# Twelve of the 64 groups of a graph attention layer summed from a weighted adjacency instead of gathered rows

**Profile.** The page is one execution under the profiler, slowest core; times in us unless marked ns, Lnnn a source line. Parts: engine busy times, 40 slices in busy tenths (PEclk is TensorE's granted clock), DMA queues, the critical chain, the costliest instruction groups (busy, mean ns, idle before and its releaser), DMA issues.

```text
span 2155.7 us, 36563 instructions
## 1 busy us (share of the span) xinstructions
PE 1683.2 (78%) x7315; PEld 1181.9 (55%) x7315; DVE 1355.0 (63%) x7317; ACT 759.7 (35%) x2625; POOL 1585.5 (74%) x1684
## 2 busy tenths in 40 slices
PE   1688887878878778887847887888877778887787
PEld 1466555555655555555535555565555555655565
DVE  7666656655655665565535766676666667666665
ACT  0233433333433333333313433343433343343344
POOL 7567777777777777777557777777777777777774
PEclk7788988888888887888868878888888898788889
DMA  9444444544444444454424444454444444444442
GB/s 221 110 107 124 122 112 109 125 108 108 126 108 108 110 124 108 108 126 108 105 76 110 130 113 113 112 132 112 115 122 119 112 119 125 112 119 124 114 116 57
DMA packets 347018, 249.56 MB, mean 116 GB/s; under 512 B 52704, under 2 KB 319968, under 8 KB 346912
## 3 DMA queue, kind: packets, MB, share of 16 engines
q1 hardware_dynamic: 293664, 138.61, 24.5%
q0 software_dynamic: 53248, 109.98, 21.2%
HBM read 236.66 MB, written 11.79 MB: 115 GB/s over the span
## 4 chain that ended last, share of the span: by engine, by line
POOL 43%; issue 22%; DVE 16%; PE 15%; DMA 3%; DVEq 1%; SPq 1%; POOLq 0%; ACT 0%
POOL planes L369 43%; PE ps_sum L1046 9%; DVE product L706 5%; DVE planes L671 4%; DMA planes<-hidden,src_idx 2%; PE ps_chain L1029 1%; PE ps_sum L1055 1%; DVE score_part L706 1%; PE ps_chain L1021 1%; PE ps_chain L1023 1%; PE ps_chain L1022 1%; DMA src_idx<-src 1%; DVE peak L751 1%; DVE peak_b L748 1%; DVE product L716 0%
## 5 line engine op out<-in xcount | busy, mean ns | idle before, releaser
L1046 PE MATMUL ps_sum<-planes 128*128 128x260 f32 x3328 | 1091.1, 478 | 1.0 <-ACT planes L1182 0.3
L369 POOL DMA_INDIRECT planes<-hidden,src_idx x832 | 789.9, 949 | 278.8 <-issue 250.8
L369 POOL DMA_INDIRECT planes<-features,src_idx x780 | 741.0, 950 | 253.4 <-issue 241.0
L1046 PEld LDWEIGHTS ps_sum<-planes 128*128 128x128 f32 x3328 | 735.0, 237 | 199.8 <-ACT planes L1182 34.9
L706 DVE CUSTOM_DVE_ANT_0 product<-planes,ps_vec 128x256 f32<-128x256 f32 x1664 | 586.9, 416 | 21.3 <-DVE planes L671 13.4
L1182 ACT ACTIVATE planes<-planes,alpha 128x128 f32<-128x128 f32 x1664 | 525.3, 391 | 4.1
L671 DVE TENSOR_SCALAR planes<-column,rel 128x128 f32<-128x128 f32 x1664 | 345.6, 299 | 2.4 <-issue 0.2
L1149 ACT ACTIVATE window_t<-ps_turns 128x128 f32<-128x128 f32 x128 | 35.5, 277 | 883.6 <-PE ps_turns L986 854.5
L748 DVE SCALAR_TENSOR_TENSOR peak_b<-head_pen,ps_chain,peak_a 128x13 f32<-128x13 f32 (+1 forms) x128 | 30.5, 238 | 474.9 <-PE ps_chain L1029 474.9
L1021 PE MATMUL ps_chain<-shift_down,run_fwd 128*1 128x128 f32 x256 | 53.1, 292 | 255.6 <-DVE run_bwd L730 255.6
L1021 PEld LDWEIGHTS ps_chain<-shift_down,run_fwd 128*1 128x1 f32 x256 | 10.9, 81 | 293.5 <-DVE run_bwd L730 293.5
(11 more groups left out here) (158 smaller groups left out, 1544.9 us busy)
## 6 DMA issues: line engine op xcount, KB each, us to landing
planes<-edge_attr SPq DMA_DIRECT2D x128, 832.0 KB
planes<-hidden,src_idx POOLq DMA_INDIRECT x832
planes<-features,src_idx POOLq DMA_INDIRECT x780
hidden<-result SPq DMA_DIRECT2D x64, 64.5 KB
window<-x SPq DMA_DIRECT2D x64, 64.0 KB
window<-hidden SPq DMA_DIRECT2D x64, 64.0 KB
residual<-x SPq DMA_DIRECT2D x64, 64.0 KB
out<-result SPq DMA_DIRECT2D x64, 64.0 KB
```

Source lines behind the costliest of these rows:

```text
L369: nc.gpsimd.indirect_dma_start(planes[:, X_OF[slot], t, 0:width], None, what[0:N, :], bass.IndirectOffsetOnAxis(ap=src_idx[:, slot, t:t + ...
L1046: ins = T.matmul(ps_sum[b][:, 0:S_COLS], planes[:, HOT_OF[slot], t, 0:D], added_of(slot, t), start=t == 0, stop=alone and t == K - 1)
```

**Starting point.**

- time, median of 3: 2163.61 us (2161.86 to 2164.11)
- profiled execution: 2157.63 us, span 2155.7 us
- TensorE matmul busy: 1683.2 us (78%)
- VectorE busy: 1355.0 us (63%)
- ScalarE busy: 759.7 us (35%)
- GpSimd busy: 1585.5 us (74%)
- mean granted TensorE clock: 0.844
- chain of waits: GpSimd 43%, issue 22%, VectorE 16%, TensorE 15%

**Task.**

```python
for l in range(W.shape[0]):
    hh = h @ W[l]
    rh = r_h @ Wr[l]
    hs = hh[src]
    e = hs @ a[:d] + (hh @ a[d:2 * d])[dst] + rh @ a[2 * d:]
    e = jnp.where(e > 0, e, NEG_SLOPE * e)
    alpha = _segment_softmax(e, dst, n)
    msg = alpha[:, None] * (hs + rh)
    agg = jax.ops.segment_sum(msg, dst, num_segments=n)
    h = jax.nn.relu(agg + hh @ Loop[l])
x = _layernorm(x + h)
```

**Modification.** With 64 groups there are now 13 turns of four gathered groups (52 in all), and the first 12 groups of a layer become dense ones (GD), one for each turn, worked on over three turns: scored in one, built and summed in the next, closed in the one after. Of a dense group no rows are gathered. VectorE picks the sources' scores out of products of a one-hot with the node table's score column. For each of its 13 tiles TensorE multiplies a weighted one-hot of the source row with a one-hot of (block, step) to give a tile of the adjacency, 588 columns, and ScalarE copies it from PSUM to SBUF. 49 products of the node table with 156 columns of that adjacency, one for each block of 128 nodes, then sum it. The node table is loaded to SBUF again for the second layer. `BUILDS` says at which place of which slot tiles are built, `SUMMED` where the 49 products stand: in slots 2 and 3, at the places after the group's own sums ("summed", "end"), none at "features" and "rows", which lie between those sums. Smaller parts: masks in bf16, `product` two deep instead of four, `window` two deep instead of four.

```diff
-JUNK = 4
+JUNK = 2
+SPAN = 12
+COLS = K * SPAN
+HALF = COLS // 2
+def split(groups):
+    turns = (groups + RING + 1) // (RING + 1)
+    return turns, groups - RING * turns
...
+        Z_PARTS = ((0, 7), (7, K))
+        BUILDS = {0: {"rows": (0, 1), "summed": (2, 3), "end": (4,)},
+                  1: {"features": (5, 6), "rows": (7, 8), "summed": (9, 10), "end": (11, 12)}}
+        SUMMED = {2: {"features": (0, 0), "rows": (0, 0), "summed": (0, 12), "end": (12, 24)},
+                  3: {"features": (24, 24), "rows": (24, 24), "summed": (24, 36), "end": (36, BLOCKS)}}
...
+                def picks(d, m, part):
+                    dve.wait_ge(z_made, 2 * (m - 1) + part + 1)
+                    first, end = Z_PARTS[part]
+                    for t in range(first, end):
...
+                        V.scalar_tensor_tensor(picked[:, t % JUNK, :], column[:, 0:BLOCKS], of_group(block_p, d, t),
+                                               ps_high[:, at:at + BLOCKS], ALU.is_equal, ALU.mult,
+                                               accum_out=rider_d[:, t:t + 1]).then_inc(picks_made, 1)
...
+                def cell_factors(d, m, tiles):
+                    for c in tiles:
+                        done = K * (m - 1) + c
+                        wait_past(dve, built_high, done if c == 0 else done - 1)
+                        V.tensor_scalar(aimed[c % 2][:], column[:], of_group(row_c, d, c), alpha_c[:, c:c + 1],
+                                        ALU.is_equal, ALU.mult)
+                        V.tensor_scalar(keyed[c % 2][:], iota[:], of_group(key_c, d, c), None,
+                                        ALU.is_equal).then_inc(aimed_made, 1)
...
+                def build_cells(m, tiles):
+                    for c in tiles:
...
+                        wait_past(pe, low_taken, done)
+                        T.matmul(ps_low[:, 0:LOW_KEYS], aimed[c % 2][:], keyed[c % 2][:, 0:LOW_KEYS],
+                                 start=True, stop=True).then_inc(built_low, 1)
+                        wait_past(pe, high_taken, done)
+                        T.matmul(ps_high[:, 0:KEYS - LOW_KEYS], aimed[c % 2][:], keyed[c % 2][:, LOW_KEYS:KEYS],
+                                 start=True, stop=True).then_inc(built_high, 1)
...
+                def sum_cells(l, m, blocks):
...
+                    for blk in range(first, end):
+                        ins = T.matmul(ps_low[:, 0:COLS], table[:, blk, 0:D], cells_of(blk),
+                                       start=blk == 0, stop=blk == BLOCKS - 1)
...
+                            def fill(place):
+                                if building(kind):
+                                    build_cells(of_built, BUILDS.get(slot, {}).get(place, ()))
+                                    if slot in SUMMED:
+                                        sum_cells(l, of_built, SUMMED[slot][place])
...
                             add_edges(slot, n, range(TURN_AT, FEATURES_AT))
                             if has_before:
                                 next_features(l, before, n - 1)
+                            fill("features")
                             rows_at = K - 1 if last and slot == RING - 2 else ROWS_AT
                             add_edges(slot, n, range(FEATURES_AT, rows_at))
...
+                            fill("rows")
                             if has_after:
                                 lay_rows(l, after_turn, after, n + 1, False)
...
                             ins.then_inc(summed_up, 1)
+                            fill("summed")
                             if has_after:
                                 back_to_columns(after, n + 1)
...
+                            fill("end")
...
+                def take_cells(m, tiles):
+                    for c in tiles:
...
+                        act.wait_ge(built_low, done)
+                        A.activation(cells_of_tile(c, 0, LOW),
+                                     ps_low[:, 0:LOW_KEYS].rearrange("p (b s) -> p b s", s=SPAN),
+                                     ACT.Copy).then_inc(low_taken, 1)
+                        act.wait_ge(built_high, done)
+                        A.activation(cells_of_tile(c, LOW, BLOCKS),
+                                     ps_high[:, 0:KEYS - LOW_KEYS].rearrange("p (b s) -> p b s", s=SPAN),
+                                     ACT.Copy).then_inc(high_taken, 1)
```

More of the change, by code:

```diff
@@ new lines, in gnn_program @@
+        src_row = sb("src_row", [P, GROUP])
+        iota = sb("iota", [P, KEYS])
+        keyed = [sb(f"keyed{b}", [P, KEYS]) for b in range(2)]
+        aimed = [sb(f"aimed{b}", [P, P]) for b in range(2)]
+        row_c = sb("row_c", [P, GD, K])
+        key_c = sb("key_c", [P, GD, K])
+        block_p = sb("block_p", [P, GD, K])
+        place_at = sb("place_at", [HALF, 2, GD])
+        alpha_rows = sb("alpha_rows", [K, P])
+        alpha_c = sb("alpha_c", [P, K])
+        picked = sb("picked", [P, 2, BLOCKS])
@@ L500, in body @@
-                            if not first:
+                            i = RING * turn + slot
+                            n = l * GS + i + 1
+                            d, m = turn - 1, l * GD + turn
+                            if kind != "first":
                                 sp.wait_ge(summed_up, n - RING)
                                 sp.sem_inc(passed, 1)
[L503 to L518, removed]
+                                load_edges(GD + i, slot)
+                                if slot == 0:
+                                    load_dense_rows(l, d, m)
@@ L520, in grouped @@
+                            if slot == 2 and closing(kind) and l == L - 1:
+                                load_residual(turn - 2)
+                            if slot == 3 and kind in ("middle", "last"):
+                                store_dense(l, turn - 3, m - 2)
+                        if kind == "first":
+                            if l == 0:
+                                store_features()
+                            else:
+                                load_table_again()
                     turns(sp, body)
-                for slot in range(RING):
-                    store(L - 1, G - RING + slot, slot, L * G - RING + slot + 1)
@@ L523, in grouped, with nothing @@
-                sp.wait_ge(stored, 16 * G * L)
+                def nothing(slot):
+                    pass
+                finish_layer(L - 1, nothing)
             def anything():
@@ new lines, in low_hots, with dense_hots @@
+                def low_hots(m):
+                    dve.wait_ge(src_row_loaded, 16 * m)
+                    V.tensor_scalar(src_row[:], src_row[:], partition[:, 0:1], None,
+                                    ALU.is_equal).then_inc(low_hots_made, 1)
+                def dense_hots(d, m):
+                    wait_past(dve, edges_d_added, m - 1)
+                    for t in range(K):
+                        ins = V.tensor_scalar(hot_edges[:, 0, t, 0:D], column[:], of_group(rel, d, t),
+                                              None, ALU.is_equal)
+                    ins.then_inc(hots_d_made, 1)
@@ new lines, in places, with dense_inverse @@
+                def places(d, m):
+                    wait_past(dve, summed_up_d, m - 1)
+                    for h in range(2):
+                        ins = V.tensor_scalar(place[:, h, :], column[0:HALF, :],
+                                              place_at[:, h, bass.ds(d, 1)], None, ALU.is_equal)
+                    ins.then_inc(place_made, 1)
+                def dense_inverse(m):
+                    dve.wait_ge(summed_up_d, m)
+                    V.tensor_scalar(total_d[:], ps_sum_d[:, C_ONE:C_ONE + 1], TINY, None,
+                                    ALU.max).then_inc(total_d_made, 1)
+                    dve.wait_ge(total_d_made, m)
+                    V.reciprocal(inv_total_d[:], total_d[:]).then_inc(inv_total_d_made, 1)
@@ L807, in grouped, with body @@
                         node_riders()
-                    score_group(l, 0, 0, False, nothing, nothing, l == 0)
-                    def body(turn, first, last):
+                    score_group(l, 0, 0, nothing, nothing, nothing, nothing, l == 0)
+                    V.tensor_copy(held_peak[0:1, GD - 1:GD], peak[0:1, 0, 0:1]).then_inc(held_peak_made, 1)
+                    def body(turn, kind):
+                        first, last = kind == "first", kind == "last"
+                        ours, built, closed = turn, turn - 1, turn - 2
+                        of_ours, of_built, of_closed = (l * GD + turn + 1 - k for k in range(3))
@@ L811, in body @@
                         for slot in range(RING):
-                            n = l * G + RING * turn + slot + 1
+                            n = l * GS + RING * turn + slot + 1
                             has_before = not (first and slot == 0)
+                            has_after = not (last and slot == RING - 1)
                             before = step_on(slot, turn, -1)
```

(90 more changed lines are left out.)

862 lines of the change are left out of this document (753 added, 109 removed).

**Effect.** New time over old: 1.2583, so slower.

The kernel takes 2720.68 us (median of 4 runs, 2718.37 to 2726.34) against 2162.74 us for the kernel before: a ratio of 1.2583, 95% interval 1.2561 to 1.2605. It is 558 us slower. The profiled execution took 2721.13 us, its span is 2719.3 us, its mean granted clock 0.89 (before: 0.844).

A forecast was written before the change was run, and what follows sets the result against it. The prediction took turns of TensorE and VectorE, in order with waits, to replace the gathers as the bound: 12 x 87.5 plus a first turn of 70 is 1120 us a layer, two are 2240, plus 25 gives 2265 us, range 2100 to 2400.

The forecast's parts named there:

- The gathers set the time before and would cease to: GpSimd's gathers: 2137 us of the 2157.6 before; with 104 groups gathered 1737 us, no longer setting the end.
- The bar that a turn had to beat: Four gathered groups and one dense one had to beat five groups of gathers, 5 x 16.7 = 83.5 us.
- TensorE would be busy for 80 to 93 us a turn: TensorE's work for four gathered groups and one dense one, without waits: 80 to 93 us.
- The four gathered groups: Their TensorE work in a turn: 52.6 us as the busy line has it, estimated 42 if the clock stays high.
- The dense group: Its TensorE work: 15.9 us to build, 15.9 to sum, some 6 to 8 for the rest; 38 to 40 us.
- its own edges, picks and turns: The dense group's TensorE work besides building and summing, put at some 6 to 8 us.
- The price of 1.04 ns a column: TensorE's fast-clock cost per column, from six instructions of 260 columns in 1.63 us; each product is two instructions.
- I expect 87.5 us a turn: Expected time of a turn of four gathered groups and one dense, with TensorE still waiting in each slot; 12 a layer.
- with no waits: Condition of TensorE's 80 to 93 us a turn: the engine's work alone, without waiting for VectorE's scores.
- VectorE's load: VectorE's work a turn: 10.6 us a group before, plus about 28 us of dense work, making 70 us.
- Setup and ends: Time outside the turns, put at 25 us on top of two layers' 2240 us.
- the strongest way to the other side: TensorE, fed without long gaps, stays at the fast clock: 81 us a turn, 2109 us; faster overall had chance 0.29.

**Why the prediction was wrong.**

The prediction was 2265 us, with a range of 2100 to 2400. The kernel took 2720.68 us. The direction held, the size did not.

**The main cause.** A dense group saves 13 gathers, some 16.7 us of GpSimd, and puts about 44 us of work on TensorE, where a gathered group has 11: some 17 us to build the adjacency, 15 us for the 49 products with the node table, 12 us for the rest. For the five groups of a turn (four gathered, one dense) TensorE's busy time went from 65 to 88 us in the mean of the two layers' steady stretches, while its 16 us of waiting stayed, and the turn went from 81 to 103.2 us. Over the kernel TensorE's busy time rose by 542 us and the time by 558.

Runs bear out that both the work and the waiting count. With 47 of the 49 products left out the kernel took 2551.22 us, 169 us less; with part of VectorE's dense work left out 2653.81 us, 67 us less; with both left out 2463.81 us, still some 300 us above the kernel before. With the same work only reordered, in the two ways that helped most alone, it took 2616.33 us, and moving the products between a group's own sums alone gave 46 us: their place at the slot's end is the smaller part. That the amount of TensorE work alone sets the time did not hold: by it the products left out would have given some 358 us and the reorderings nothing. That the building, the largest piece, accounts for its share was not run; it rests on its busy time. The smaller parts of the change show no cost in the waits: with `window` two deep TensorE waits for its loads 14.3 us (before: 18.6), and with `product` two deep VectorE is idle 18.2 us before its score products (before: 21.3).

**The gathers set the time before and would cease to.** Right: GpSimd's share of the chain of waits fell from 43% to 2%, and VectorE's waits for gathered rows fell from 65.8 to 18.1 us. The bar that a turn had to beat was put at 83.5 us; in the steady stretches five groups took 79.9 and 81.8.

**TensorE would be busy for 80 to 93 us a turn.** This held, at 89.0 us in layer one and 86.1 in layer two. The four gathered groups were put at 42 us if the clock stayed high and 52.6 us as before; they took 43 to 44 in the steady turns. The dense group was put at 38 to 40 us and took about 44 over the kernel, mostly because its own edges, picks and turns took 12 us instead of 6 to 8. Builds (17 us) and products (15 us) came near the 15.9 us named for each, but in part by luck. The price of 1.04 ns a column was read off 1.63 us for six instructions of 260 columns, which takes in the end of the last one; they mostly start 0.22 us apart, 0.85 ns a column. In the kernel after, at the fast clock, an instruction of 300 columns starts 0.25 us after the one before, 0.83 ns a column, so the price was a fifth to a quarter too high, and what was spent at the slow clock made up for it. A float32 product is two such instructions, 0.50 us. The Trainium skill ("FP8 and Floating Point Precision", section "TensorE Precision Notes") counts four passes for true FP32, by which 300 columns at 2.4 GHz would be an estimated 0.50 us; the trace agrees.

**"I expect 87.5 us a turn."** This is the step that failed. The prediction said that TensorE would still wait in each slot (the part of a turn that belongs to one gathered group), and then priced the turn inside the span that it had worked out "with no waits". TensorE waits 15.3 us a turn in layer one and 16.0 in layer two. Over the 22 steady turns, 103.2 us instead of 87.5 is 345 us of the 456 us by which the prediction was short. The waits point to a loop as the reason. TensorE lays rows, VectorE scans them in 0.8 us and then waits 5.4 us while TensorE finishes the group's sums and the dense work behind them. Then it lays the columns, and TensorE in turn soon waits for what VectorE has yet to do. Work added to either engine can lengthen that loop. Leaving out 151 us of VectorE's work gave 67 us, leaving out products that were 249 us of TensorE's busy time gave 169, and leaving out both gave 257, near the sum of 236. VectorE's load had been put near 70 us a turn and was 62 and 67. That sum too came near by luck: 13 keys of 588 columns were put at 4.6 times the 0.30 us of a one-hot, 18 us, and took 534 ns each, 6.9 us, while other dense operations had no term. The prediction named the waiting but gave it no term of its own.

**Setup and ends.** The other 111 us lie outside the steady turns: there 450 us passed, for which the prediction had 340 (two turns at 87.5, two first turns at 70, and 25). The passage from the last building of layer one to the first of layer two takes 202.7 us, at a mean granted clock of 0.82. In it GpSimd waits 77.5 us for the last dense group's store, where the kernel before waited 25.5 us for the last gathered one's.

**The clock, the strongest way to the other side.** The rival named was that shorter gaps would keep TensorE at the fast clock, a turn would take 81 us, and the kernel 2109. The clock did rise, from 0.844 to 0.89, and TensorE's busy time for a gathered group fell from 13.1 to some 11.1 us (0.4 us of it because the two mask products, now in bf16, are one instruction each instead of two). It was not enough: TensorE alone was busy for 86 us or more a turn, where 81 had been named for the whole of it. And a gap of over 4 us remains in every steady turn: after one of 4.35 us, 24 instructions took 5.25 us where 24 before it had taken 3.34.

**What to carry to other kernels.**

When work is moved off the engine that sets the pace, add up the turn on the engine that receives it, waits included. The idle time that it already has under the old pace need not be room for the new work: here 16 us in five groups stayed idle, though 22 us of work came in. Follow one item round the loop between the engines (rows, scan, columns, peaks, scores, rows) and ask what the added work stands in front of. A long wait in the list is not a gain to be had: one of 566 us was cut by 249 us, and the kernel gained 26, as the same engine then waited for much the same work one step later.

**What the runs showed of the hardware.**

- Leaving work out of TensorE can slow what remains. Without 47 of the 49 products the mean granted clock fell from 0.89 to 0.86, and the same 2704 instructions of the gathered sums took 818.5 us instead of 749.2. From the kernel before to the kernel after they became faster: 1091.1 us for 3328 is 328 ns each, 749.2 us for 2704 is 277 ns.
- The order alone does it too. With all products kept but moved between the sums, at a mean granted clock of 0.89 as before the move, the sums took 806.1 us instead of 749.2, and the products 333.1 instead of 373.8. That the work standing behind a gap pays for the slow clock would explain both; the one gap shown above fits, but no run tested it alone.
- The time of a VectorE operation is far from proportional to its columns: comparing 48 columns instead of 588, a twelfth, took 259 ns instead of 534 in the mean, half.
